# A third buffer for turned pieces, and one TensorE order over both readings of an adjacency matrix

**Trace summary.** The page is one execution under the profiler, slowest core; times in us unless marked ns, Lnnn a source line. Parts: engine busy times, 40 slices in busy tenths (PEclk is TensorE's granted clock), DMA queues, the critical chain, the costliest instruction groups (busy, mean ns, idle before and its releaser), DMA issues.

```text
span 1662.1 us, 14047 instructions
## 1 busy us (share of the span) xinstructions
PE 1220.9 (73%) x3170; PEld 589.9 (35%) x3170; DVE 1237.6 (74%) x1845; ACT 662.7 (40%) x2833; POOL 947.3 (57%) x1266
## 2 busy tenths in 40 slices
PE   1015264387387696797997889798989989896698
PEld 1012031233243342343443444344444444442454
DVE  5475676766687787798799579798697969786644
ACT  3444345445364554554654012322323233335111
POOL 1211424244365475488585359899988998975001
PEclk9998677688698798799999889998999999998589
DMA  9999989999999899899998478778876887776555
GB/s 315 403 340 378 348 293 358 299 316 326 285 310 316 247 321 301 238 299 291 266 292 242 127 225 245 238 239 258 245 232 214 265 254 232 245 220 152 104 128 150
DMA packets 240435, 438.68 MB, mean 264 GB/s; under 512 B 88264, under 2 KB 138568, under 8 KB 240352
## 3 DMA queue, kind: packets, MB, share of 16 engines
q0 software_dynamic: 153472, 288.45, 58.8%
q1 hardware_dynamic: 86880, 149.35, 27.6%
HBM read 415.69 MB, written 20.97 MB: 263 GB/s over the span
## 4 chain that ended last, share of the span: by engine, by line
PE 45%; DVE 22%; DMA 20%; POOL 6%; issue 5%; ACT 1%; SPq 0%; DVEq 0%; ACTq 0%; POOLq 0%
PE acc L523 34%; DMA raw<-in_adj 20%; DVE turned L839 7%; POOL raw L1275 5%; PE acc L718 3%; PE bank_ab L610 2%; DVE part_c L859 2%; DVE part_n L845 2%; DVE sup L878 1%; DVE raw L855 1%; DVE bn L866 1%; DVE mx L1049 1%; DVE raw L1045 1%; PE bank_c L602 1%; DVE bn L1025 1%
## 5 line engine op out<-in xcount | busy, mean ns | idle before, releaser
L1275 POOL DMA_DIRECT2D raw<-in_adj x1024 | 726.8, 717 | 505.2 <-DVE turned L839 260.9
L523 PE MATMUL acc<-turned,sup 128*128 128x512 f32 x2048 | 942.9, 619 | 89.7 <-DVE turned L839 52.2
L839 DVE STREAM_TRANSPOSE turned<-raw 128x2048 f32<-128x2048 f32 x256 | 584.3, 2297 | 145.9 <-PE acc L523 141.3
L523 PEld LDWEIGHTS acc<-turned,sup 128*128 128x128 f32 x2048 | 406.0, 200 | 603.9 <-issue 504.0
L741 ACT ACTIVATE bank_ab<-raw 128x256 f32<-128x256 f32 x576 | 213.8, 371 | 279.6 <-DMA raw<-in_adj 174.1
L795 ACT ACTIVATE raw<-raw,neg_mx 128x64 f32<-128x64 f32 x512 | 170.5, 335 | 194.6 <-POOL raw L1321 136.4
L859 DVE TENSOR_REDUCE part_c<-raw 128x3 f32<-128x768 f32 x144 | 134.5, 934 | 64.2 <-DMA raw<-in_adj 63.0
L845 DVE TENSOR_REDUCE part_n<-raw 128x1 f32<-128x1024 f32 x112 | 131.2, 1204 | 51.6 <-DMA raw<-in_adj 51.6
L559 PE MATMUL bank_d<-mid,row_st 128*128 128x4 f32 x32 | 8.1, 358 | 188.9 <-DVE nat L908 188.9
L735 ACT ACTIVATE bank_ab<-raw 128x1024 f32<-128x1024 f32 x112 | 114.8, 1025 | 72.1 <-DMA raw<-in_adj 67.2
L788 ACT ACTIVATE xnT<-bank_ab 128x128 fp32r<-128x128 f32 x64 | 17.7, 276 | 229.6 <-PE bank_c L604 180.2
(11 more groups left out here) (220 smaller groups left out, 952.1 us busy)
## 6 DMA issues: line engine op xcount, KB each, us to landing
raw<-in_adj POOLq DMA_DIRECT2D x1024, 256.0 KB, 6.4
raw<-in_adj SPq DMA_DIRECT2D x112, 1024.0 KB, 12.8
raw<-sw_dram SPq DMA_DIRECT2D x64, 256.0 KB, 7.1
sw_dram<-raw POOLq DMA_DIRECT2D x56, 256.0 KB, 4.8
sup<-in_x SPq DMA_DIRECT2D x32, 128.0 KB, 15.1
x_in<-in_x SPq DMA_DIRECT2D x16, 256.0 KB, 4.6
out_x<-raw POOLq DMA_DIRECT2D x16, 256.0 KB, 4.1
x_in<-in_L_ffn_hy_in_w SPq DMA_DIRECT2D x9, 256.0 KB, 14.6
```

The costliest lines, as they stand in the source:

```text
L523: ins = pe.matmul(acc[b][:, :], sup[:, u.J * NW + w, :], turned[:, u.m % 2, w, :], start=(u.first and w == 0), stop=(u.last and w == NW - ...
L839: dve.transpose(turned[:, p.m % 2, :, p.r * PR:(p.r + 1) * PR].rearrange("p w (u q) -> p u w q", q=Q), raw[:, p.slot, :].rearrange("p (u w ...
L1275: pool.dma_start(raw[Q * a:Q * (a + 1), p.slot, :], src).then_inc(g_in[p.slot], 16)
```

**Timings so far.**

| what | value |
|---|---|
| median of 3 runs (lowest, highest) | 1659.59 us (1659.39, 1660.28) |
| the profiled execution's own time | 1664.05 us |
| its span | 1662.1 us |
| mean granted TensorE clock | 0.883 |
| busy: PE, DVE, ACT, POOL | 1220.9, 1237.6, 662.7, 947.3 us |
| DMA, mean over the span | 264 GB/s |
| the chain that ended last: PE, DVE, DMA, POOL | 45%, 22%, 20%, 6% |

**Computes.**

```python
x = x + _L0_gnn_ref(_layernorm(x), adj, W)
# _L0_gnn_ref:
A_hat = adj + eye(N)
d_inv_sqrt = sum(A_hat, axis=1) ** -0.5
out = relu((d_inv_sqrt[:, None] * A_hat * d_inv_sqrt[None, :]) @ (x @ W.T))
x = x + _L0_ffn_ref(_layernorm(x)[None], ...)
# _L0_ffn_ref, its part by rows:
sw = softmax((xm @ W_slice.T + b_slice) / max(temperature, 1e-6))   # 8 heads x 64 slices
st = einsum('bhnc,bhng->bhgc', fx, sw) / (sw.sum(2) + 1e-5)[..., None]
ot = hydra(st)                    # a small mixer over 64 tokens
out = einsum('bhgc,bhng->bhnc', ot, sw) @ out_w.T + out_b
```

**Patch.**

`raw` has 5 slots throughout, and `turned` has 3 buffers (the sum of bytes is the same). The logits, exponentials and weights of the slice steps lie in the third buffer during the second reading. One list gives TensorE's order over both readings: the diagonal units of row 6 come after the first unit of row 7, and those of row 7 after the first unit of the second reading. The second reading takes block row 5 before block row 6. `prepare(K + 1)`, the layer norm of the next 1024 rows, moves from the start of row K to behind its 8th piece. In the slice steps the negation of the maximum is folded into the weights (a minimum of negated logits), the normalised rows are kept in 8 places in place of being computed twice, and the relu moves from VectorE to ScalarE. `HELD` is empty, so its branches do nothing.

```diff
-SLOTS = 7
-SLOTS2 = 5
+SLOTS = 5
+TURNED = 3
+HELD = ()
+AHEAD_OF_LAST = 2
...
+        if K == blocks - 2:
+            carried = diagonal
+            order.append(("degrees", K))
+            continue
+        if K == blocks - 1:
+            at = next(i for i, o in enumerate(order) if o in row_units(row))
+            order[at + 1:at + 1] = held.get(K - 2, []) + carried
+        order.append(("degrees", K))
+        if K < blocks - 1:
+            order += held.get(K - 1, []) + diagonal
+    third = {b for b in range(TURNED)} - {u.buf[1] for u in diagonal}
     for f in range(2, 2 * blocks):
...
+            i = len(second) - 1
+            u.buf = ("turned", min(third) if i == 0 else (i + seq) % 2)
+            u.buf_before = buf_user.get(u.buf)
+            buf_user[u.buf] = u
+            if i == 1:
+                order += diagonal
+            order.append(u)
...
+def block_of(f, blocks):
+    order = [blocks - 1, blocks - 3, blocks - 2] + list(range(blocks - 4, -1, -1))
+    return order[f // 2]
...
-    last_unit = {0: -2, 1: -1}
+    last_unit = {0: 0, 1: 1}
...
-    STEP0 = 2
+    STEP0 = 3
...
-        turned = sb("turned", [P, 2, NW, HB])
+        turned = sb("turned", [P, TURNED, NW, HB])
...
-        spare = raw[:, SLOTS2:SLOTS, :].rearrange("p a b -> p (a b)")
+        spare = turned[:, 2, :, :].rearrange("p a b -> p (a b)")
...
-        xns = spare[:, 3584:4096].rearrange("p (a b) -> p a b", a=4)
-        xn_a, xn_b = xns[:, 0:2, :], xns[:, 2:4, :]
+        XN = 8
+        xn = sup[:, 0:XN, :]
...
             def turn(p):
-                if p.m >= 2:
-                    dve.wait_ge(mm_done, p.m - 1)
+                u = p.unit
+                if u.buf_before is not None:
+                    dve.wait_ge(mm_done, u.buf_before.m + 1)
...
             for K, row in enumerate(first_plan):
-                if K + 1 < NB:
-                    prepare(K + 1)
                 done = 0
                 for u, pieces in row:
                     for p in pieces:
-                        if K >= 1 and done == lead(K):
+                        if K >= 1 and done == AHEAD_OF_LAST:
                             degree_scale(K - 1)
+                        if K + 1 < NB and done == PREPARE:
+                            prepare(K + 1)
...
             def finish_rows(f):
-                b = half_block(f)
-                wait_step(dve, fin_t, "out", f)
-                dve.scalar_tensor_tensor(out=nat[:, :, :], in0=bank_d[:, :].rearrange("p (t d) -> p t d", t=T4), scalar=0.0,
-                                         in1=dcol[:, b * T4:(b + 1) * T4].unsqueeze(2).to_broadcast([P, T4, D]),
-                                         op0=ALU.max, op1=ALU.mult).then_inc(fin_v.sem, 1)
-                wait_step(dve, fin_v, "relu", f)
+                dve.wait_ge(relu_done, f + 1)
...
-                    dve.tensor_reduce(mx[:, :], lt, AX.X, ALU.max).then_inc(sm_done.sem, 1)
-                    wait_step(dve, sm_done, "max", q)
-                    dve.tensor_scalar(neg_mx[:, q % 2, :], mx[:, :], -1.0, None, ALU.mult).then_inc(sm_done.sem, 1)
+                    if q >= 2:
+                        dve.wait_ge(exp_done, q - 1)
+                    dve.tensor_reduce(neg_mx[:, q % 2, :], lt, AX.X, ALU.min).then_inc(sm_done.sem, 1)
...
                     dve.reciprocal(rden[:, q % 2, :], den[:, q % 2, :]).then_inc(rd_done, 1)
-                    if q >= 2:
-                        dve.wait_ge(tt_done, q - 1)
-                    src, mean, inv = normed(q)
-                    dve.tensor_scalar(xn_b[:, q % 2, :], src, mean, inv, ALU.subtract, ALU.mult).then_inc(xb_done, 1)
...
+            def relu(f):
+                wait_step(act, fin_t, "out", f)
+                if f >= 1:
+                    wait_step(act, fin_v, "x1", f - 1)
+                b = half_block(f)
+                for t in range(T4):
+                    ins = act.activation(nat[:, t, :], bank_d[:, t * D:(t + 1) * D], ACT.Relu,
+                                         scale=dcol[:, b * T4 + t:b * T4 + t + 1])
+                ins.then_inc(relu_done, 1)
```

More of the change, by code:

```diff
@@ L38, with __init__ @@
 DECAY_MIN = -1.0e4
-Piece = namedtuple("Piece", "n slot prev landed kind K h r J m")
-Unit = namedtuple("Unit", "m K h J first last bank")
+Piece = namedtuple("Piece", "n slot prev landed kind K h r J unit")
+class Unit:
+    def __init__(self, K, h, J, first, last, bank):
+        self.K, self.h, self.J, self.first, self.last, self.bank = K, h, J, first, last, bank
+        self.m = self.buf = self.buf_before = self.ready = None
 class Steps:
@@ L71, in __init__, with piece @@
         self.n, self.held, self.count = 0, {}, {"N": {}, "C": {}}
-    def piece(self, slots, at, kind, K, h, r, J, m):
-        slot = at % slots
+    def piece(self, kind, K, h, r, J, unit):
+        slot = self.n % SLOTS
         count = self.count[kind]
         count[slot] = count.get(slot, 0) + (64 if kind == "C" else 16)
-        p = Piece(self.n, slot, self.held.get(slot), count[slot], kind, K, h, r, J, m)
+        p = Piece(self.n, slot, self.held.get(slot), count[slot], kind, K, h, r, J, unit)
         self.held[slot] = self.n
@@ L80, in piece, with unit, plan_readings @@
         return p
-def plan_first_reading(blocks, ring):
-    plan, m = [], 0
+    def unit(self, u):
+        pieces = [self.piece("C", u.K, u.h, r, u.J, u) for r in range(2)]
+        u.ready = pieces[-1].n + 1
+        return u, pieces
+def plan_readings(blocks, ring):
+    first, second, order = [], [], []
+    buf_user, seq = {}, 0
+    held = {}
     for K in range(blocks):
-        sums = [("N", h, r, J) for J in range(K + 1, blocks) for h in range(2) for r in range(2)]
+        skip = K + 1 if K in HELD else K
+        last = K + 1 if K in HELD else K
+        sums = [("N", h, r, J) for J in range(skip + 1, blocks) for h in range(2) for r in range(2)]
@@ L88, in plan_first_reading @@
         below = [("C", h, J) for J in range(K) for h in range(2)]
-        row = []
-        for item in sums[:2] + spread(below, sums[2:]) + [("C", h, K) for h in range(2)]:
+        keep = [("H", h, K + 1) for h in range(2)] if K in HELD else []
+        row, diagonal = [], []
+        for item in sums[:2] + spread(below + keep, sums[2:]) + [("C", h, K) for h in range(2)]:
             if item[0] == "N":
                 _, h, r, J = item
-                row.append((None, [ring.piece(SLOTS, ring.n, "N", K, h, r, J, None)]))
-            else:
[L95 to L104, removed]
-    for f in range(2, 2 * blocks):
[L106 to L111, removed]
+                row.append((None, [ring.piece("N", K, h, r, J, None)]))
@@ new lines, in plan_readings @@
+                continue
+            kind, h, J = item
+            u = Unit(K, h, J, J == 0, J == last, (2 * K + h) % 4)
+            row.append(ring.unit(u))
+            if kind == "H":
+                u.buf = ("held", h)
+                held.setdefault(K, []).append(u)
+            else:
+                u.buf = ("turned", seq % TURNED)
+                seq += 1
+                if J == K:
+                    diagonal.append(u)
+                else:
+                    order.append(u)
@@ new lines, in plan_readings @@
+            u.buf_before = buf_user.get(u.buf)
+            buf_user[u.buf] = u
+        first.append(row)
+        if K == blocks - 2:
+            carried = diagonal
+            order.append(("degrees", K))
+            continue
+        if K == blocks - 1:
[4 more added lines that the diff above has]
+            order += held.get(K - 1, []) + diagonal
@@ new lines, in plan_readings @@
+    third = {b for b in range(TURNED)} - {u.buf[1] for u in diagonal}
+    for f in range(2, 2 * blocks):
+        I, h = block_of(f, blocks), f % 2
+        start = I + 2 if I in HELD else I + 1
+        for J in range(start, blocks):
+            u = Unit(I, h, J, J == start, J == blocks - 1, (f + 2) % 4)
+            second.append((f, *ring.unit(u)))
+            i = len(second) - 1
+            u.buf = ("turned", min(third) if i == 0 else (i + seq) % 2)
+            u.buf_before = buf_user.get(u.buf)
+            buf_user[u.buf] = u
+            if i == 1:
+                order += diagonal
+            order.append(u)
@@ L114, in gnn_slice_ffn, with row_units @@
+    m = 0
+    for o in order:
+        if isinstance(o, Unit):
+            o.m = m
+            m += 1
+    return first, second, order, m, diagonal[-1].m + 1
+def row_units(row):
+    return [u for u, _ in row if u]
+def block_of(f, blocks):
+    order = [blocks - 1, blocks - 3, blocks - 2] + list(range(blocks - 4, -1, -1))
+    return order[f // 2]
 def gnn_slice_ffn(nc, x, adj, gnn_W, W_fx, b_fx, W_x, b_x, W_slice, b_slice, temperature, in_w, conv_w,
@@ L120, in gnn_slice_ffn @@
     ring = Ring()
-    first_plan, m1 = plan_first_reading(NB, ring)
-    n1 = ring.n
-    second_plan, m2 = plan_second_reading(NB, ring, m1)
+    first_plan, second_plan, pe_order, m_all, m_first = plan_readings(NB, ring)
```

(112 more changed lines are left out.)

102 lines of the change are left out of this document (55 added, 47 removed).

**Effect.** The kernel needs nearly the same time, 0.23% less.

| what | before | after |
|---|---|---|
| median (lowest, highest), 20 runs each | 1659.88 us (1654.76, 1663.21) | 1655.67 us (1651.02, 1659.42) |
| ratio to before, 95% interval | | 0.9977 (0.9968 to 0.9985) |
| span of the profiled execution | 1662.1 us | 1653.0 us |

The change is faster by about 4 us, 0.2%. The forecast was 1620 us, 1590 to 1652.

What follows compares the result with a forecast made beforehand. It took DMA as the limit to about 880 us, then a TensorE-VectorE loop, with TensorE and POOL nearly full between 1100 and 1300 us. 27 + 12 + 5 + 2 - 6 = 40 us gained gave 1620 us, range 1590 to 1652.

Steps and rivals of the forecast that it cites:

- Two slots fewer in the first reading: First reading, where DMA is the limit: two slots fewer lose 6 us in pauses of VectorE.
- A DMA share of 1.05 between 750 and 800 us: First reading: taken as full DMA engines up to about 880 us, making TensorE's 11.4 us idle only partly worth something.
- priced only at the end of row 6, at 5 us: First reading: the carried diagonals of row 6 fill part of TensorE's 11.4 us idle time, gaining 5 us.
- VectorE's savings, said to lie in the loop with TensorE: Second reading: 46.9 us taken from VectorE ahead of what TensorE waits for; a bit over half counts, 27 us.
- TensorE's order and the later first finish at the seam between the readings: Seam, 900 to 960 us: a unit ahead of the diagonals and the later first finish keep TensorE and DMA fed, 12 us.
- The tail: Chain of softmax steps at the end: loses some negations of 0.37 us, gaining 2 us.
- The rival of the prediction: First reading: five slots let loads run dry at seven row ends, 50 us, time 1664 us; chance of slower 0.11.

**Why the prediction was wrong.**

The main cause of the measured outcome is the exchange of two load slots for a third buffer of turned pieces. It costs about 20 us net, which cancels most of the about 25 us that the other parts bring: with the moved layer norm and VectorE's savings put alone into the kernel before, seven slots and two buffers kept, it took 1634.16 us (ratio 0.9859, 0.9838 to 0.9880), against 1655.67 us for the whole change and about 1660 us before. The loss lies in the first reading: the degree sums of row 6 (rows of blocks are counted from 0 to 7), up to which TensorE's order is the old one, start at 772.8 us with seven slots and two buffers and at 790.0 us in the changed kernel. That is 17.2 of the 17.4 us by which its first reading is longer.

Point by point, as the prediction put it:

- **Two slots fewer in the first reading, "where DMA is the limit: I count 6 us lost". This is the step that failed.** The kernel before with five slots in the first reading and nothing else changed took 1726.12 us, 66.6 us more, 61.2 us of it in the first reading. The share of the DMA engines between 100 and 300 us fell from 1.00 to 0.86, and VectorE's wait for data up to 900 us rose from 151 to 215 us. A DMA share of 1.05 between 750 and 800 us had been read as a limit that holds up to 880 us and that slots hardly touch; it was seven slots that kept the share high, and not everywhere: in the 40 us around the degree sums of row 3 it was 0.84 before and 0.74 with five slots. The Trainium skill, page "Trainium Kernel Development and Optimization", section Best Practices, advises to double-buffer so that DMA overlaps compute; here even five buffers were too few for that overlap (share 0.86), and the traces put the price of the sixth and seventh together at 61 us, with two buffers of turned pieces.
- **What the third buffer does in the first reading was priced only at the end of row 6, at 5 us.** TensorE's idle time at the end of row 6 did not shrink at all: it waits for the degree sums before the carried order can help (10.47 us, before 9.62 us), and at 750 to 800 us it is busy 36.5 us against 38.6. But elsewhere VectorE's wait for TensorE before its turns fell from 64.4 to 19.8 us. With five slots and the layer norm at the row's start, the third buffer brings 30.5 us up to the degree sums of row 6 (816.8 against 847.3 us), with TensorE's order the same. The whole times say the same: 1726.1 us for the kernel before with five slots less 1681.9 us for the changed kernel with the layer norm at the row's start is 44.2, less the 14.4 us of VectorE's savings about 30.
- **The moved layer norm was not in the sum.** With it back at the row's start the changed kernel took 1681.94 us, 26 us more; with seven slots it is worth 13.7 us of the first reading (900.4 against 914.1 us). It shortens VectorE's pause at the row end: around the degree sums of row 3 the DMA share rose from 0.84 to 1.04 with it. That such a pause costs more the fewer the slots are fits 26 against 13.7 us, but the two kernels also differ in the third buffer, so this is argued and not shown.
- **VectorE's savings, said to lie in the loop with TensorE, at 27 us.** The direction was right and the size half: with nearly equal work put back the changed kernel took 1670.07 us, 14.4 us more. TensorE waits for VectorE's row (47.7 us before, 40.8 after), and 39 of the 40.8 us lie in seven waits of 4.8 to 6.5 us; in the unit read from the trace, one with two slice steps, the second step's row stands behind two turns of 4.5 us together. The order of VectorE's queue sets much of that wait: with the slice part ahead of the turns it fell to 16.1 us. Still it is no remedy: the kernel took 1711.84 us, because VectorE then waits for ScalarE's copy, ScalarE for its exponentials and these for POOL.
- **TensorE's order and the later first finish at the seam between the readings, at 12 us.** The new order of TensorE there is worth nothing that can be measured: 1656.67 us (ratio 0.9972) with the old order against 1655.67 us (0.9977). The wait for the degree sums, 8.4 us, stands ahead of it in both. The later first finish and the new order of block rows bring nothing that can be seen either: with VectorE's work put back the second reading takes 586.6 us, before 587.2 us.
- **The tail, at 2 us.** It moved from 160.8 to 160.6 us, and it lay between 158.2 and 160.8 us in all the kernels profiled.
- **The rival of the prediction** was that loads run dry at the seven row ends for 7.2 us each, 50 us in all, and the chance for slower was 0.11. It had the mechanism: the DMA share falls around the row ends, and more with five slots. Its size, 50 against 61 us, came near in the sum and not in its parts: with five slots alone the degree sums came 9.4 us later in row 0 already, 44 us later in row 3, 60.8 us later in row 6 and 61.3 us later in row 7, so the early rows cost most and the last almost nothing. The time did not end on its side because about 30 us of the third buffer, 26 us of the moved layer norm and 14 us of VectorE's savings stood against 67 us of the slots.

**What to carry to other kernels.**

When on-chip memory is moved from one pool of buffers to another, price both sides: a DMA share near 1 over a long stretch says that the present depth nearly suffices, not that it is spare, and a run of the kernel before with only the smaller pool tells it at once. A pause of the consuming engine and the depth of the load ring belong together: split the pause first (13.7 us here for moving one block of instructions), then judge the depth. A wait that is found between two engines over a whole stage should be located unit by unit, since work taken off the engine waited for only helps where it stands in front of the result.

**What the runs showed of the hardware.**

VectorE's normalisation of one 128x128 tile took 320 ns at the least and 1871 ns at the most in the kernel after. All 16 that took over 1.3 us overlapped an elementwise instruction of POOL (128x512, 1.28 us) and ended 0.09 to 0.10 us behind it, as here in the kernel after:

```profile
1268.82 1.83 DVE L1173 TENSOR_SCALAR store<-store,mvx,rstd 128x128 f32<-128x128 f32 x1
...
1269.28 1.28 POOL L1437 TENSOR_TENSOR turned<-turned 128x512 f32<-128x512 f32 x1
```

VectorE's ends at 1270.65 us, just behind POOL's at 1270.56 us; at 1277.36 us, with POOL between two such instructions, the same took 0.34 us. With the second normalisation gone the mean of the one that stays rose from 624 to 738 ns. The Trainium skill, page "Perfetto Trace Analysis", section Optimizing Scalar/DVE Operations, says that GPSIMD shares an SBUF read port with VectorE and that a two-port VectorE operation holds it as an exclusive lock. The rows fit two engines that take turns at a port, but here VectorE's instruction is the one that got longer, while POOL's kept its 1.28 us; no run here took POOL's instruction away.
